# Biases of two graph layers' projections added by VectorE, projections taken out by VectorE a step later, one load phase merged

## The edit

The one-row bias products leave PE in both layers. In the first, VectorE takes the 384 projected columns out of PSUM and adds the bias in the same operation, one step later than ScalarE took them out; in the second, VectorE adds the bias to the state `z` before the output product is added, and ScalarE takes out the last product one step later. The biases are loaded over all partitions. Both layers get one more step. The load of `graph_bias`, a phase of its own between the layers, joins the first layer's loads.

```diff
-            for i in range(GROUPS + 2):
+            for i in range(GROUPS + 3):
                 last_tensor(pe, i)
...
@@ layer1_end
-        bias = sb("bias", [1, 3 * D])
-        ones = sb("ones", [1, P])
+        bias = sb("bias", [P, 3 * D])
...
-            sp.dma_start(bias[:, :], bqkv.rearrange("(a c) -> a c", a=1)).then_inc(w_loaded, 16)
+            sp.dma_start(bias[:, :], bqkv.partition_broadcast(P)).then_inc(w_loaded, 16)
+            sp.dma_start(*next_bias).then_inc(w_loaded, 16)
...
-                    nc.tensor.matmul(qkv_ps[j][:, b, 0:3 * D], z_t[i % 2][:, a * P:(a + 1) * P], w[:, :],
-                                     start=True, stop=False)
-                    last = nc.tensor.matmul(qkv_ps[j][:, b, 0:3 * D], ones[:, :], bias[:, :], start=False, stop=True)
+                        last = nc.tensor.matmul(qkv_ps[j][:, b, 0:3 * D], z_t[i % 2][:, at:at + P], w[:, :],
+                                                start=True, stop=True)
...
                 nc.scalar.copy(z_t[i % 2][:, :], z_ps[i % 2][:, :]).then_inc(z_t_ready, 1)
-                for j in range(2):
-                    two = slice(4 * g + 2 * j, 4 * g + 2 * j + 2)
-                    act.wait_ge(multiplied, 2 * i + j + 1)
-                    nc.scalar.copy(q[:, two, :], qkv_ps[j][:, :, 0:D])
-                    nc.scalar.copy(kv[:, two, :], qkv_ps[j][:, :, D:3 * D]).then_inc(taken, 1)
...
+            if step >= 3:
+                i = step - 3
+                for j in range(2):
+                    two = slice(4 * order[i] + 2 * j, 4 * order[i] + 2 * j + 2)
+                    dve.wait_ge(multiplied, 2 * i + j + 1)
+                    V.tensor_tensor(q[:, two, :], qkv_ps[j][:, :, 0:D],
+                                    bias[:, 0:D].unsqueeze(1).to_broadcast([P, 2, D]), ALU.add)
+                    V.tensor_tensor(kv[:, two, :], qkv_ps[j][:, :, D:3 * D],
+                                    bias[:, D:3 * D].unsqueeze(1).to_broadcast([P, 2, 2 * D]), ALU.add)
+                    V.drain()
+                    V.engine_nop().then_inc(taken, 1)
@@ layer2_end
-                    nc.tensor.matmul(out_ps[step % 2][:, a, :], acc_t[step % 2][:, a * P:(a + 1) * P], w_out[:, :],
-                                     start=True, stop=False)
-                    last = nc.tensor.matmul(out_ps[step % 2][:, a, :], ones[:, :], bias[:, :], start=False, stop=True)
+                    last = nc.tensor.matmul(out_ps[step % 2][:, a, :], acc_t[step % 2][:, a * P:(a + 1) * P],
+                                            w_out[:, :], start=True, stop=True)
...
                 nc.scalar.copy(z_t[i % 2][:, :], z_ps[:, :]).then_inc(z_t_ready, 1)
+            if step >= 3:
+                i = step - 3
                 act.wait_ge(sup_done, i + 1)
...
+                V.tensor_tensor(four(z, step), four(z, step), bias[:, :].unsqueeze(1).to_broadcast([P, 4, D]), ALU.add)
+                V.drain()
@@ program
-            g_bias = sb2("g_bias", [P, 1])
-            copy_dram(nc, "in3", [(g_bias[:, :], a["graph_bias"].partition_broadcast(P))])
```

More of the change, by code:

```diff
@@ L1037, in _ @@
                     last_scalar(act, i)
-            for i in (GROUPS, GROUPS + 1):
+            for i in range(GROUPS, GROUPS + 3):
                 last_scalar(act, i)
@@ L1177, in norm_sums, with layer1_end @@
     return sums, mean, var, dev, square, eps, mean_ready, squared, dev_ready, eps_ready
-def layer1_end(nc, ident, z, acc, denom, wqkv, bqkv, q, kv, kv_dram):
+def layer1_end(nc, ident, z, acc, denom, wqkv, bqkv, q, kv, kv_dram, next_bias):
     order, _ = group_order()
@@ L1216, in store @@
             sp.wait_ge(kv_stored, 16 * GROUPS)
[L1218 to L1225, removed]
-            for j in range(2):
[L1227 to L1230, removed]
-                    nc.tensor.matmul(qkv_ps[j][:, b, 0:3 * D], z_t[i % 2][:, a * P:(a + 1) * P], w[:, :],
-                                     start=True, stop=False)
-                    last = nc.tensor.matmul(qkv_ps[j][:, b, 0:3 * D], ones[:, :], bias[:, :], start=False, stop=True)
-                last.then_inc(multiplied, 1)
         def tensor(pe, step):
             if step == 0:
[L1238 to L1241, removed]
+                pe.wait_ge(w_loaded, 48)
+            if 0 <= step - 2 < GROUPS:
+                i = step - 2
+                pe.wait_ge(z_ready, i + 1)
+                if i >= 2:
+                    pe.wait_ge(z_t_ready, i - 1)
+                for a in range(4):
+                    last = nc.tensor.transpose(z_ps[i % 2][:, a * P:(a + 1) * P], z[:, 4 * order[i] + a, :],
+                                               ident[:, :])
+                last.then_inc(z_turned, 1)
+                pe.wait_ge(z_t_ready, i + 1)
+                for j in range(2):
+                    if i >= 1:
+                        pe.wait_ge(taken, 2 * (i - 1) + j + 1)
+                    for b in range(2):
+                        at = (2 * j + b) * P
+                        last = nc.tensor.matmul(qkv_ps[j][:, b, 0:3 * D], z_t[i % 2][:, at:at + P], w[:, :],
+                                                start=True, stop=True)
+                    last.then_inc(multiplied, 1)
         def scalar(act, step):
@@ L1259, in scalar @@
                                      ).then_inc(dev_ready, 1)
-            if step >= 2:
+            if 0 <= step - 2 < GROUPS:
                 i = step - 2
-                g = order[i]
                 act.wait_ge(z_turned, i + 1)
@@ L1275, in vector @@
             if step == 0:
[L1276 to L1279, removed]
+                V.memset(eps[:, :], 1e-5).then_inc(eps_ready, 1)
+                dve.wait_ge(w_loaded, 48)
             if step < GROUPS:
@@ L1329, in parts @@
         w_out, w_3 = sb("w_out", [P, D]), sb("w_3", [P, D])
-        bias = sb("bias", [1, D])
-        ones = sb("ones", [1, P])
+        bias = sb("bias", [P, D])
         acc_t = [sb(f"acc_t{j}", [P, CHUNK]) for j in range(2)]
@@ L1349, in load @@
             sp.dma_start(w_3[:, :], w3).then_inc(w_loaded, 16)
-            sp.dma_start(bias[:, :], bout.rearrange("(a c) -> a c", a=1)).then_inc(w_loaded, 16)
+            sp.dma_start(bias[:, :], bout.partition_broadcast(P)).then_inc(w_loaded, 16)
         def store(sp):
@@ L1362, in tensor @@
                 pe.wait_ge(w_loaded, 48)
-                pe.wait_ge(eps_ready, 1)
             if step < GROUPS:
@@ L2717, in program @@
             kv = sb2("kv", [P, T, 2 * D])
+            g_bias = sb2("g_bias", [P, 1])
             with ExitStack() as l1:
@@ L2753, in program @@
                             scores1, ranks, values, rest_units, rest_i, top, acc, denom,
-                            layer1_end(nc, ident, z, acc, denom, a["Wqkv"], a["bqkv"], q, kv, kv_dram))
-            g_bias = sb2("g_bias", [P, 1])
-            copy_dram(nc, "in3", [(g_bias[:, :], a["graph_bias"].partition_broadcast(P))])
+                            layer1_end(nc, ident, z, acc, denom, a["Wqkv"], a["bqkv"], q, kv, kv_dram,
+                                       (g_bias[:, :], a["graph_bias"].partition_broadcast(P))))
             own_absent2 = sb2("own_absent2", [P, T])
```

## The computation

```python
# L1: attention over the edges, 4 heads
out = elu(einsum('hij,jhf->ihf', softmax(e), hp).reshape(n, 128))
x = layernorm(x + out)
# L2 begins with a projection of that x, and ends with another
qkv = x @ Wqkv + bqkv                      # 128 -> 384
...
scores = scores + graph_bias * adj_matrix
...
out = attn_out @ Wout + bout               # 128 -> 128
x = layernorm(x + out)
# L3 begins with
support = x @ W.T
```

## Where the time went without the edit

| | |
|---|---|
| time, median of 3 | 2999.96 us (2997.0 to 3003.51) |
| the profiled execution | 3002.69 us, span 3000.6 us |
| PE / VectorE / ScalarE / GpSimd busy | 66% / 71% / 47% / 46% |
| mean granted TensorE clock | 0.802 |
| the two graph layers concerned | about 2480 to 2840 us of the span |

### Its profile

One profiled execution on the slowest core, in us unless ns is written; L12 is line 12 of the kernel. 1 busy time (PEld: TensorE's weight loads), 2 busy tenths in 40 slices (PEclk: granted clock), 3 DMA queues, 4 the chain that ended last, 5 costly groups with the idle time before them and its releaser, 6 DMA issues. The chain is left out here.

```text
span 3000.6 us, 40413 instructions
## 1 busy us (share of the span) xinstructions
PE 1985.0 (66%) x12784; PEld 1557.7 (52%) x12784; DVE 2141.0 (71%) x6330; ACT 1423.5 (47%) x2383; POOL 1366.9 (46%) x850
## 2 busy tenths in 40 slices
PE   2878768888888768999999999540221253556400
PEld 2778726666667637888888887510221141214300
DVE  3898858888888638888888888638988355436642
ACT  1343338888888626766777666110110052313310
POOL 0000008866787605666666545762011137217275
PEclk9998979999999979999999999755665565555555
DMA  8999710000000012333232232520000023103111
GB/s 283 422 425 423 335 5 4 5 5 5 6 7 6 5 51 93 95 91 99 88 96 90 93 98 73 84 59 0 2 2 2 5 56 88 46 30 102 46 51 38
DMA packets 96321, 263.57 MB, mean 88 GB/s; under 512 B 22338, under 2 KB 57348, under 8 KB 83556
## 3 DMA queue, kind: packets, MB, share of 16 engines
q1 hardware_dynamic: 78692, 230.48, 22.1%
q0 software_dynamic: 17408, 30.46, 4.1%
HBM read 241.25 MB, written 19.63 MB: 87 GB/s over the span
## 5 line engine op out<-in xcount | busy, mean ns | idle before, releaser
L1811 POOL TENSOR_TENSOR l_prob<-l_prob,l_logit 128x1024 f32<-128x1024 f32 x256 | 602.1, 2362 | 569.6 <-ACT l_logit L1831 556.8
L1934 PE MATMUL l_acc_ps<-rows,l_turned 128*128 128x129 f32 x4096 | 572.1, 286 | 15.4 <-ACT l_turned L1840 14.6
L1934 PEld LDWEIGHTS l_acc_ps<-rows,l_turned 128*128 128x128 f32 x4096 | 516.0, 197 | 47.0 <-ACT l_turned L1840 40.9
L1840 ACT ACTIVATE l_turned<-l_turn_ps 128x512 f32<-128x512 f32 x512 | 305.6, 597 | 249.2 <-PE l_turn_ps L1923 248.1
L1987 DVE MAX8 l_cand<-l_logit 128x8 f32<-128x128 f32 x2048 | 402.3, 276 | 10.6 <-ACT l_logit L1823 4.8
L1923 PE MATMUL l_turn_ps<-unit_matrix,l_prob 128*128 128x128 f32 x2048 | 319.8, 286 | 82.7 <-POOL l_prob L1811 79.2
L170 PE MATMUL nb_r_ps<-rows,nb_adj_t 128*128 128x129 f32 x2048 | 257.1, 290 | 111.5 <-DMA nb_adj_t<-adj_tiles 111.5
L1923 PEld LDWEIGHTS l_turn_ps<-unit_matrix,l_prob 128*128 128x128 f32 x2048 | 241.8, 146 | 159.8 <-POOL l_prob L1811 113.9
L170 PEld LDWEIGHTS nb_r_ps<-rows,nb_adj_t 128*128 128x128 f32 x2048 | 252.0, 205 | 116.4 <-issue 56.8
L1850 ACT ACTIVATE l_prob<-l_logit,l_neg_top 128x1024 f32<-128x1024 f32 x256 | 292.0, 1144 | 5.5 <-DVE l_neg_top L1995 5.1
L1910 PE MATMUL l_logit_ps<-k_t,q_t 64*128 64x512 f32 x1024 | 276.6, 639 | 10.7 <-ACT l_logit L1823 7.7
(11 more groups left out here) (370 smaller groups left out, 3358.5 us busy)
## 6 DMA issues: line engine op xcount, KB each, us to landing
adj_rows<-adj SPq DMA_DIRECT2D x32, 2048.0 KB, 19.0
nb_adj_t<-adj_tiles SPq DMA_DIRECT2D x64, 1024.0 KB, 14.7
l_adj_t<-adj_tiles SPq DMA_DIRECT2D x128, 512.0 KB, 3.9
xa_dram<-l_out_tile SPq DMA_DIRECT2D x64, 64.0 KB, 3.7
kv_dram<-kv SPq DMA_DIRECT2D x8, 512.0 KB, 2.9
hp_dram<-fl_hp SPq DMA_DIRECT2D x8, 272.0 KB, 2.4
hp<-hp_dram SPq DMA_DIRECT2D x1, 2176.0 KB, 10.4
zx_dram<-rows SPq DMA_DIRECT2D x1, 2048.0 KB, 8.6
```

What stands on the lines that cost most here:

```text
L1811: nc.gpsimd.tensor_tensor(p[:, wide(c)], p[:, wide(c)], mask[:, wide(c)], ALU.mult).then_inc(kept_ready, 1)
L1840: nc.scalar.activation(turned[g % 2][:, :], turn_ps[g % 2][:, :], ACT.Relu, scale=-1.0 if g // 2 < signs else 1.0).then_inc(turn_copied, 1)
L1934: last = nc.tensor.matmul(acc_ps[:, :], turned[g % 2][:, a * P:(a + 1) * P], rows[:, 4 * g + a, :], start=(g == 0 and a == 0), stop=(g == ...
```

## On the chip

Change in run time: -2.6%.

The kernel after takes 2920.41 us (median of 4 runs, 2917.72 to 2923.49) against 2999.83 us (4 runs) before: ratio 0.9739, 95% interval 0.9728 to 0.9751, faster by 79.4 us. The forecast was 2939 us with a range from 2927 to 2958: the direction was right, and the gain was 18 us larger than forecast, outside the range.

A forecast was written before the change was run, and what follows sets the result against it. The prediction took a chain running in turns over three engines as the bound, with VectorE often waiting for ScalarE's weights. Gains 37 + 19 + 3 + 4 = 63 us, less 2 for gather stalls, gave 2939 us, range 2927 to 2958.

The forecast's parts named there:

- Chunk stage of the first layer: First layer's chunks: nearly all of VectorE's 47.5 us wait goes, 10 us of take-outs come in, leaving 37 us gained.
- The gathers as a cap: First layer's chunks: gathers should not cap the gain, slack becomes a few us only; 2 us taken off for stalls.
- Tail of the first layer: After the last chunk, three groups' projections on PE each lose 6.3 us of one-row products: 19 us gained.
- The separate load: Load of one bias value, 2684.96 to 2688.27 in the profile before: it goes, 3.3 us gained.
- Second layer: 4 us weights wait goes, two output-product waits shrink 2.9 us each, eight 0.75 us bias adds are paid: net 4 us.
- The prediction's way to a slower kernel: Weights late for ScalarE's own work, no wait shrinks, VectorE's added 20 + 6 us lands on the chain: 3023 us; slower 0.015.

## Looking back

### Why the prediction was right in its direction and too small in its gain

**Main cause.** The kernel became faster by 79.4 us (2999.8 to 2920.4 us) mainly because the one-row bias products (a row of ones times the bias row, added up in PSUM) left PE in the first of the two layers. With these products alone left out there, and every take-out left on ScalarE, the kernel took 2934.2 us, 65 us less than before. They cost more than their own instructions: with the bias products of both layers run over 128 rows instead of one, the same number of PE instructions and nothing moved between engines, the kernel took 2944.8 us, 54 us less than before. The rest of the change alone, with the first layer's one-row products kept on PE, took the kernel to 2954.6 us, 44 us less than before: the parts overlap. The forecast was a gain of 61 us. By the two traces it fell short mostly by 11.3 us in the first layer's tail and by 5.8 us in the second layer.

**Chunk stage of the first layer: right.** The prediction said that VectorE's 47.5 us of waits for ScalarE's exponentials would go and that 10 us of take-outs would come in, 37 us net. The two traces show 157.8 and 120.6 us, 37.2 us. It took the two parts of the change as one cause, and here they are two that overlap: leaving the products out gained 36.6 us of it by itself, and moving the take-outs to VectorE one step later, with the products still on PE, 33.2 us. Either is nearly enough. The reading that fits both: ScalarE is late only if it has to stand at the take-out in its own program order and the product before it is also long.

**The gathers as a cap: a term that did not come.** The prediction said that the gathers would leave a few us of slack and took off 2 us. In the kernel after the wait for them in this layer is 5.5 us, as before (5.2). They show up only where nothing was moved to VectorE: with the products left out alone the wait was 12.3 us.

**Tail of the first layer: the step that failed.** The prediction priced the removal as the products' own PE time, half of a group's 12.6 us: three times 6.3 us, 19 us. The tail went from 50.3 to 20.1 us, 30.3 us. The mechanism, less work on PE, was right; the price of what stays was wrong. It was left at 6.3 us a group, taken from rows in which every second pair of instructions was of one row:

- Between one-row products, an instruction of the projection proper held PE for 0.79 us; without them, or with products of 128 rows in their place, 0.64 us at the same 1.2 GHz. That is 1.2 us for a group's remaining eight. The first group's eight, from their start to that of the next transposes, took 4.45 us where they had taken 6.3: 1.9 us less, 1.2 of them by the spacing, the rest with the clock, which averaged 0.54 in that part of the tail. The weight loads don't explain it: before, one of 128 rows took 311 ns on average, and one of one row 308 ns. The Trainium skill, in "TensorE: Matmul & The Clock Gate", LDWEIGHTS (loading the stationary operand), has such a load's time go by its columns and not by its rows; by that, the trace agrees.
- The granted clock stayed at 0.50 (1.2 GHz) through the whole layer before, with PE at work for 41.25 of the tail's 46.4 us. After, it was 1.00 (2.4 GHz) for the last two groups, whose eight instructions took 2.7 us, counted in the same way, where they had taken 6.3: 3.6 us less each (1.2 by the spacing, 2.4 by the clock), and 0.5 us less for each one's transposes. With the one-row products put back into the changed kernel it was 0.50 again through the layer, and the tail 49.0 us; with products of 128 rows in the old kernel it was 0.78 in the tail. In the kernel before itself it was 0.50 around the second layer's last one-row products and 0.83 some us behind them. So what holds the clock down here is the one-row products, not the stage nor PE's idle time. The Trainium skill, "TensorE: Matmul & The Clock Gate", Part 1: The HAM clock gate, table of the two states, gives a busy PE the full clock; by it the tail before would have run at 2.4 GHz. The kernel before is a case where a PE busy for nine tenths of 46 us did not get it, and here the measurement decides.
- These terms add up to 1.9 + 7.2 + 1 = 10.1 us of the 11.3 us that the forecast fell short by. Another 1.6 us is a wait of PE for ScalarE's copy ahead of the second group, 2.24 us before and 0.68 us after; behind the last group 0.3 us was lost.

**The separate load: right.** The prediction said that the phase that loads one bias value would go, 3.3 us between two loads' starts; after, the second layer's first load stands right behind the first layer's end (PE's last group starts at 2603.30, the load at 2611.28), and no such phase lies between. It was not tried by itself.

**Second layer: mis-sized, 4 us against 9.8.** The prediction counted on the 4 us wait for weights, took 2.9 us off each of the two waits for the output product and paid 6 us for eight bias adds on VectorE. Those two waits together fell from 11.1 to 1.3 us, not by 5.8: the remaining products also became shorter, eight instructions in 1.9 us (0.23 each) instead of 0.36 us each, and the adds (5.5 us) stand right ahead of the wait, so that in part they fill it. The trace before already had the shorter price: where eight instructions of 128 columns ran without one-row ones between them, they took 2.08 us, at the same clock. VectorE's wait for ScalarE's standard deviation (`a_dev`) also fell, from 4.4 to 2.0 us. Putting this layer's end back as it was cost 8.5 us. The old kernel with 128-row products has this layer in 144.1 us, as the changed one (144.0), with nothing on VectorE: again it is the one-row products.

**The prediction's way to a slower kernel** was that the weights are late for ScalarE's own work and table loads, so that no wait shrinks and VectorE's added work lands on the chain. It fell: no wait for weights is left after the change. About 10 us of VectorE's take-outs (17.7 us in all) do stand in the chunk stage, but in place of 47.5 us of waits.

**What stays open.** How many rows a product needs for the shorter spacing and for the clock was not tried, nor whether the values in the rows matter; only 1 and 128 rows were run. Nor was it tried whether one-row products hold the clock down with no 128-row ones between them, and why the mixture spaces instructions wider is not shown. How the 54 us that the kernel with 128-row products gained split between spacing and clock is known for single groups only (12.6 us before; 10.2 us at 0.64 us each; 7.0 us with the clock up part of the way).

### What to carry to other kernels

When a kind of instruction is removed from an engine, do not price what remains by the rows of the mixture: look for a stretch of the same trace in which the remaining kind runs alone; the second layer before had one. If a busy PE's granted clock never leaves 0.5, look for one-row products too: here they were the cause, and a bias product over 128 rows (1/128 of the bias in each), a change of a few lines, brought 54 of the 79 us. An engine's waits that two edits could each remove are to be counted once.

### What the runs showed of the hardware

- A float32 instruction of 384 columns on PE took 0.79 us at the granted clock 0.50 where pairs of 128 rows and pairs of one row alternate, and 0.64 us at the same clock where all have 128 rows, whether the weights alternate between two tiles or not. For 128 columns it was 0.36 and 0.23 us, so what the mixture adds is nearly the same per instruction (0.15 and 0.13 us) and not a share of its columns.
- With such a mixture the granted clock stayed at 0.50 (1.2 GHz) over 211 us, also in the tail, where PE was at work for 41.25 of 46.4 us. With products of 128 rows in their place it rose to 2.4 GHz in every group of the layer.
- Halving PE's work in a layer did not leave it at the lower clock: the changed kernel's mean in that layer is 0.61, against 0.50, with PE at work for 43.3 us instead of 110.0 us.
